# A two-layer graph network: the one-hots' positions lie in PSUM, and a group's sums wait for the next group's one-hots

**Profile.** The page is one execution under the profiler, slowest core; times in us unless marked ns, Lnnn a source line. Parts: engine busy times, 40 slices in busy tenths (PEclk is TensorE's granted clock), DMA queues, the critical chain, the costliest instruction groups (busy, mean ns, idle before and its releaser), DMA issues.

```text
span 3227.5 us, 84116 instructions
## 1 busy us (share of the span) xinstructions
PE 2340.8 (73%) x31810; PEld 2096.0 (65%) x31810; DVE 2151.4 (67%) x4538; ACT 1501.1 (47%) x2925; POOL 2393.5 (74%) x2188
## 2 busy tenths in 40 slices
PE   3266777777777777776525688888888888888876
PEld 2145766666666667665514577777777777778765
DVE  7467888898989898974412456656656556666554
ACT  1023444444444444443202356666556556666544
POOL 5567777777777777777737777777777777777776
PEclk7568888889889998987757789989989989999999
DMA  3224445445444444454232466667666667666653
GB/s 98 92 71 107 124 118 126 118 124 123 120 118 125 124 124 120 122 127 97 57 97 68 122 149 147 151 148 160 147 148 156 143 148 161 149 147 156 157 128 76
DMA packets 714678, 402.70 MB, mean 125 GB/s; under 512 B 573425, under 2 KB 678589, under 8 KB 714030
## 3 DMA queue, kind: packets, MB, share of 16 engines
q1 hardware_dynamic: 644648, 319.56, 39.0%
q0 software_dynamic: 69632, 77.73, 11.9%
HBM read 263.09 MB, written 133.99 MB: 123 GB/s over the span
## 4 chain that ended last, share of the span: by engine, by line
POOL 28%; DVE 21%; PE 21%; issue 18%; DMA 6%; ACT 4%; DVEq 1%; SPq 0%; POOLq 0%; ACTq 0%
POOL rows L651 24%; PE psum L1446 10%; DVE pick L1121 6%; POOL list_rows L666 4%; DVE onehot L961 2%; PE psum L1711 2%; DVE slot_pick L1108 2%; DVE in_list L1080 2%; DMA rows<-in_x,src_idx 2%; PE psum L1491 2%; DMA shared<-in_edge_attr 2%; ACT away L732 1%; DMA rows<-msg_table,src_idx 1%; ACT stage L753 1%; DVE ranks L1040 1%
## 5 line engine op out<-in xcount | busy, mean ns | idle before, releaser
L651 POOL DMA_INDIRECT rows<-in_x,src_idx x896 | 1003.7, 1120 | 336.7 <-issue 263.9
L651 POOL DMA_INDIRECT rows<-msg_table,src_idx x896 | 1004.3, 1121 | 327.1 <-issue 274.2
L753 ACT CAST stage<-psum 128x384 bf16<-128x384 f32 x1200 | 536.4, 477 | 603.5 <-PE psum L1491 601.2
L1491 PE MATMUL psum<-table,slot_pick 125*128 125x192 bf16 x2400 | 416.1, 257 | 336.7 <-ACT stage L753 177.3
L732 ACT ACTIVATE away<-psum,part 128x512 f32<-128x512 f32 x384 | 263.9, 687 | 657.5 <-DVE pick L1121 652.3
L1108 DVE TENSOR_SCALAR slot_pick<-psum,part_col 125x512 bf16<-125x512 f32 x600 | 447.1, 745 | 81.5 <-PE psum L1473 79.5
L1534 PE MATMUL psum<-slots,pick 100*128 100x64 bf16 x9216 | 479.7, 195 | 5.2 <-ACT pick L736 4.2
L1121 DVE TENSOR_TENSOR pick<-psum,part_col 100x1024 bf16<-100x1024 f32 x384 | 470.4, 1225 | 12.9 <-PE psum L1512 0.5
L975 DVE TENSOR_TENSOR acc<-acc,psum 64x48 f32 x832 | 164.7, 198 | 450.0 <-PE psum L1446 430.8
L1491 PEld LDWEIGHTS psum<-table,slot_pick 125*128 125x128 bf16 x2400 | 180.3, 101 | 399.8 <-DVE slot_pick L1108 284.0
L1534 PEld LDWEIGHTS psum<-slots,pick 100*128 100x128 bf16 x9216 | 427.1, 99 | 11.2 <-issue 6.3
(11 more groups left out here) (145 smaller groups left out, 3498.3 us busy)
## 6 DMA issues: line engine op xcount, KB each, us to landing
slot_rows<-stage SPq DMA_DIRECT2D x600, 192.0 KB
slots<-slot_rows SPq DMA_DIRECT2D x192, 600.0 KB
shared<-in_edge_attr SPq DMA_DIRECT2D x207, 256.0 KB
rows<-in_x,src_idx POOLq DMA_INDIRECT x896
rows<-msg_table,src_idx POOLq DMA_INDIRECT x896
x_parts<-table SPq DMA_DIRECT2D x1, 4687.5 KB
table<-msg_parts SPq DMA_DIRECT2D x1, 4687.5 KB
msg_parts<-shared SPq DMA_DIRECT2D x47, 96.0 KB
```

The costliest lines, as they stand in the source:

```text
L651: pool.indirect_dma_start(out=rows[:, h, k * d:(k + 1) * d], out_offset=None, in_=from_table, in_offset=bass.IndirectOffsetOnAxis(ap=src_i ...
L753: nc.scalar.copy(stage[:, b, part * hop_f:(part + 1) * hop_f], hop_ps[n][at % 2]).then_inc(s.staged, 1)
L1491: last = nc.tensor.matmul(hop_ps[n][at % 2][:, i * d3:(i + 1) * d3], slot_pick[:, chunk % SLOTS, c * SLOT:(c + 1) * SLOT], table[:, chunk ...
```

**Starting point.**

| what | value |
|---|---|
| median of 3 runs (lowest to highest) | 3235.63 us (3226.94 to 3243.22) |
| profiled execution: time, span | 3229.34 us, 3227.5 us |
| busy, share of the span: TensorE, VectorE, ScalarE, GpSimd | 73%, 67%, 47%, 74% |
| mean granted TensorE clock | 0.86 |
| one-hot compares (L961) | 416 of 128x768, 395.3 us in all, 950 ns each |
| gather issues of layer 0 (L651) | 896, 1003.7 us in all, 1120 ns each |
| sums of groups (L1446), matmuls | 3322 with messages or picked rows, 391.1 us; 1792 with gathered rows, 218.6 us |
| chain of work that ended last | GpSimd 28%, VectorE 21%, TensorE 21%, issue 18%, DMA 6%, ScalarE 4% |

**Computes.**

```python
# layer 0
agg = segment_sum(x[src], dst, num_segments=12500)
h = relu((x + agg) @ W1 + b1)
x = layernorm(x + (h @ W2 + b2))
# layer 1
messages = gelu(concat([x[src], edge_attr]) @ W_msg + b_msg)
agg = segment_sum(messages, dst, num_segments=12500)
x = layernorm(x + gelu(((1 + eps) * x + agg) @ W_upd + b_upd))
```

**Patch.** The positions 0 to 95 with which the one-hots are compared are no longer an SBUF tile (`iota_w`) but columns 128 to 223 of PSUM bank 0, the bank whose columns 0 to 95 hold the sums of a group. They are written there once, after the transposes that used bank 0 have been read. The matmuls of group g now wait until the one-hots of group g + 1 are made (at the last group, of group g itself), so that TensorE does not write the bank while VectorE reads the positions; the one-hots of group g + 2 waited for the sums of group g before as well.

```diff
-        iota_w = sb("iota_w", [P, WINDOW])
...
         sums_ps = bank(0)[0:d, 0:WINDOW]
+        iota_ps = bank(0)[:, P:P + WINDOW]
...
-            nc.vector.tensor_copy(iota_w[:, :], iota_wi)
+            dve.wait_ge(src_copied, 4)
+            nc.vector.tensor_copy(iota_ps, iota_wi)
...
                 nc.vector.tensor_tensor(
                     onehot[:, h, :, :],
-                    iota_w[:, :].rearrange("p (a n) -> p a n", a=1).to_broadcast([P, GROUP, WINDOW]),
+                    iota_ps.rearrange("p (a n) -> p a n", a=1).to_broadcast([P, GROUP, WINDOW]),
                     dst_loc[:, g * GROUP:(g + 1) * GROUP].rearrange("p (g a) -> p g a", a=1)
                     .to_broadcast([P, GROUP, WINDOW]), ALU.is_equal).then_inc(s.onehot_ready, 1)
...
             def sum_group(n, g, of_tile):
...
-                pe.wait_ge(s.onehot_ready, g + 1)
+                pe.wait_ge(s.onehot_ready, min(g + 2, n_groups))
```

**After the run.** The kernel now needs 4.6% less time.

The changed kernel takes 3085.64 us (median; 3079.85 to 3092.11 us), the kernel before 3237.2 us in the runs beside it. The ratio is 0.9535, with a 95% interval of 0.9503 to 0.9567: 151 us, or 4.7%, less.

A forecast was written before the change was run, and what follows sets the result against it. The prediction took GpSimd's successive gather issues to pace layer 1 and, less so, layer 0; gains of 95 and 35 us, together 130 us off 3235.63 us, gave about 3105 us, between 3030 and 3190 us.

The forecast's parts named there:

- The excess of the issues is caused by VectorE instructions with two SBUF inputs: GpSimd's gather issues: mean 1121 ns against 0.94 us undisturbed, read as a blockage by VectorE instructions with two SBUF inputs.
- The excess of the issues is about 160 us a layer, most of it from the one-hots: GpSimd's gathers in each layer: 896 x 0.18 us, about 160 us, which moving one one-hot input to PSUM should remove.
- The forecast's check: Per pair of groups: two one-hots at about 0.9 us each, some 1.8 us of a pair's 14.3 us.
- Not all of it comes back: Both layers: TensorE (layer 1) and VectorE (layer 0), each 0.8 to 0.9 busy, keep part of 160 us from returning.
- Some 95 us in layer 1 and 35 us in layer 0: Expected gain by layer: some 95 of 160 us in layer 1, some 35 us in layer 0, together 130 us.
- The new wait is cheap: TensorE's sums waiting for the next one-hots: the compare at 2545.74 ends 3 us before the sum at 2549.69.
- The forecast's way to a slower end: Alternating sums and one-hots stall TensorE 0.2 us a group, 83 us, GpSimd's excess stays: about 3315 us; slower: chance 0.05.
- A PSUM operand may add 10 ns to the compare: VectorE's one-hot compare: gains nothing itself; reading an operand from PSUM may add some 10 ns to 0.95 us.

**Why the prediction was right.**

The forecast was 3105 us in a range of 3030 to 3190 us; the kernel takes 3085.64 us instead of 3237.2 us, a gain of 151 us where 130 us were forecast. The mechanism was right; the division of the gain between the layers was less so, and its two errors have opposite signs.

**The main cause.** The one-hot compare read two tensors from SBUF, and 314 of the 416 compares held up one of GpSimd's indirect-DMA issues each, which then took up to 2.8 us instead of 0.94 us, 289 us in all. With the positions in PSUM it reads one tensor from SBUF, and no issue ends late behind it: in layer 1 the longest gather issue is 961 ns. GpSimd's busy time fell by 290 us, and since GpSimd paced the kernel, 151 us came off the end. With the operand left in SBUF and only the new wait added, the kernel took 3227.94 us, as before; with GpSimd relieved of 380 other issues, moving the operand gained nothing (3071.31 against 3068.56 us).

- *The excess of the issues is caused by VectorE instructions with two SBUF inputs: right.* The compares made one by one from SBUF against a scalar of each partition, with nothing in PSUM and no new wait, brought layer 1's mean issue from 1121 to 955 ns, nearly as far as the change did (944 ns). The forecast read this from two issues: one that met a compare took 2.30 us, one that met an add with an input in PSUM (L1291) kept 0.94 us. The second was thin evidence, for that issue had run for 0.75 us when the add began. The whole trace bears it out: 95 issues met that add and no other VectorE instruction, and none took more than 0.005 us over 0.944 us. The Trainium skill (SBUF — State Buffer, Who interferes with whom) states that a VectorE instruction with two SBUF inputs contends with a GpSimd instruction that reads SBUF; the traces agree, with an excess of 289 us on issues that end 0.82 us behind such a compare.
- *The excess of the issues is about 160 us a layer, most of it from the one-hots: right for layer 1, less so for layer 0.* Layer 1's gather issues took 1004.3 us before and 845.7 us after, 159 us less. Layer 0's took 1003.7 and 891.6 us, 112 us less; its list issues, which the forecast did not count, gave 19 us more (201.5 to 182.7 us). What is left of layer 0's gathers, 46 us over 944 ns an issue, is in good part that of the other compares with two SBUF inputs, which the forecast named: 81 of the issues end behind the bin compare (128x400), with 22 us. The forecast's check, 1.8 us of a pair of groups' 14.3 us, was rough: a pair of layer 1 took 15.2 us (1579.2 / 104; 14.3 stands in no row), and the held issues cost it 1.5 us (157.9 / 104).
- *Not all of it comes back, since TensorE and VectorE stand close behind: right.* Without 380 of GpSimd's 384 list issues the kernel before took 3068.56 us and the changed kernel 3071.31 us. So about 3070 us is where the kernel stands when GpSimd has still less to do, and the change went most of the way to it. The freed time that was not used is waiting: for TensorE's picks 198.3 us after, 37.6 us before.
- *Some 95 us in layer 1 and 35 us in layer 0: the term that was mis-sized.* Layer 1 gave 85 us, from its first gather to its last (1579.2 to 1493.9 us). Layer 0 gave 59 us, to its last gather (1605.0 to 1545.8 us). That the total came as near as it did is partly luck: 10 us too much in one layer stand against 24 us too little in the other. I read a VectorE that is 0.8 to 0.9 busy as a wall; in 300 to 1500 us it went from 1042.62 to 1058.04 us busy, of 1200, and did not stop layer 0 before that.
- *The new wait is cheap: right.* The wait alone, with the positions still in SBUF, gave 3227.94 us against 3231.67 us, a ratio of 0.9987 (0.9969 to 1.0004). In the changed kernel TensorE's sums sat idle for a one-hot for 2.8 us in all. The forecast's way to a slower end, in which sums and one-hots hold each other up by 0.2 us a group, did not come about.
- *A PSUM operand may add 10 ns to the compare: no cost is seen.* It took 948 ns after and 950 ns before.

**What to carry to other kernels.**

Where GpSimd issues DMAs without pause, read the spread of the issue and not only its mean: a median of 944 ns with a mean of 1121 ns says that something holds up some of them, and the timeline names it by what stands at a fixed distance before the end of the long ones, here the end of a compare 0.82 us sooner. Moving one input of the VectorE instruction that it meets from SBUF to PSUM removed the hold-up here (longest gather issue of layer 1: 961 ns), at no cost to VectorE. Making that input a scalar of each partition removed most of it (mean issue 955 ns), at 255 us of VectorE's busy time (650.6 against 395.3 us). Before hoping for all of the freed time, take more work off the engine in an experiment, and see where the next limit stands: here it stood at about 3070 us, and half of the freed time went into waiting.

**What the runs showed of the hardware.**

**What a hold-up costs.** Of the 416 compares of the kernel before, 314 held up one issue each, at a mean excess of 289 / 314 = 0.92 us. The compare's own time never rose above 1.01 us. A held issue ends 0.82 us behind the compare's end, whenever it began. The issue of 2.53 us had run for 0.76 of its usual 0.94 us when the compare began, and still it ended 0.82 us after the compare's end, as though nearly all of it were done again. An issue that begins inside the compare loses 0.12 us less than the overlap (0.25 us for the 1.19 us issue, of 0.37 us), one that began before it loses far more.

**Which issues are held.** In the trace of the kernel before, 151 issues began inside a one-hot compare with more than 0.15 us of it to run, and 147 of them ended late in this way; the 37 that began later inside it kept their time. Of the 295 issues that were already running when a compare began, half came out long, and they divide by the instruction in front of the compare. Where it was the pick (the compare of 100x1024 that makes the one-hots of the picked rows, with one input in PSUM, 1.22 us), all 133 came out long; elsewhere 14 of 162. With the new wait alone added it was the same, 135 of 135 and 11 of 165. Behind the pick the hold reaches back: each of the 157 issues that began later than 0.1 us after the pick's start and before the compare's start was held, among them 24 that at 0.94 us would have ended before the compare began. The pick alone does not do it, as the changed kernel shows, where it holds up none. So it can be settled before a compare starts, while VectorE still runs the instruction in front of it, that an issue will be held; why this is so behind the pick and not behind other instructions, no run here tells.

The Trainium skill (SBUF — State Buffer, Who interferes with whom) says that whichever instruction issues first blocks the other. By the starts in the trace, 148 of the 162 issues that had begun before a compare not behind a pick kept their time, which agrees; but those compares were not delayed in their turn (at most 1.01 us long), and behind a pick the issue was the one that was held although it had begun first. Whether the compare had claimed its inputs before its start in the trace, and what inside the issue waits, the read of the indices or another step, no run here tells.
